# Sixteen gathered row tiles and eight result places in the expert loop of a fused two-layer kernel

## The chip, the cores and the metric

The kernel runs on one core of one Trainium2 chip. The metric is the device time of one execution in microseconds (us), shorter being better. The core has a matrix engine (TensorE, PE in the profile), a vector engine (VectorE, DVE), a scalar engine (ScalarE, ACT), GpSimd (POOL) and a queue that only issues transfers (SyncE, SP). Each works through its own list of instructions in order and waits on semaphores for the others. A transfer (DMA) that an engine issues raises a semaphore by 16 when it has landed. POOL issues the gathers and scatters here, since their row numbers are data.

## The reference

Eight sequences of 128 tokens with 256 features pass through four steps, each added to the running `x`: a long convolution mixed with the context, a mixture of experts (16 experts, 6 chosen, plus a shared part), a recurrence with exponential decay, and a second mixture of experts. The change lies in that last step. Its core:

```python
w_topk, sel = jax.lax.top_k(probs, K)                 # E, K, F = (32, 4, 176), CAP = 128
buf = jnp.zeros((E, CAP + 1, Hq), x.dtype).at[sorted_e, dest].set(x[tok])[:, :CAP]
g = jnp.einsum('ech,ehf->ecf', buf, w_gate)
u = jnp.einsum('ech,ehf->ecf', buf, w_up)
y = jnp.einsum('ecf,efh->ech', jax.nn.silu(g) * u, w_down)
gath = y[sorted_e, jnp.minimum(pos, CAP - 1)]
out = jnp.zeros((T, Hq), x.dtype).at[tok].add(gath * wv[:, None])
```

Each of the 1024 tokens goes to four of 32 experts, and an expert takes up to 128 of them. So an expert's work is one tile of 128 rows by 256 features in, and one tile of the same size out.

## The kernel before, in words

The first mixture of experts, the recurrence and the shared part of the second mixture fill the time up to about 404 us of the span. They are not touched but for the names of three semaphores.

The end of that stretch builds tables: for each of the four choices a one-hot matrix (`OHA`, a piece of a large scratch buffer called `AREA`) is multiplied on TensorE, and VectorE makes from the product, for each expert, the row numbers to fetch (`SRC`), the places to write to (`DST`) and the weights of the rows (`WS`). Then it raises `tables_ok`, and the one-hot matrices are dead.

The expert loop follows, one tile per expert, j = 0 to 31, and the order of each engine's work is written out by hand:

- POOL (lines 805 to 810) issues ten gathers ahead (`GAHEAD`); then for each j the gather of tile j + 10, if there is one, and the scatter of tile j. A gather (L768) writes the tile's 128 rows into one of eight places of `XG` (`GR`); from the ninth on it waits until TensorE has read the tile that was there (`tx`). A scatter (L774) waits until the scaled result is there (`yout`) and writes it to `y_rows` in HBM.
- TensorE, for each j: transposes of the rows of tile j + 1 (L1655, `rows_t`, which waits for the gather), transposes of the hidden values of j - 2 (L1677), the gate and up products of j (L1668), the down product of j - 2 (L1690), which waits for `AT`.
- ScalarE, for each j, in this order: the result of j - 3 scaled into one of four places of `Y` (L956, `result_out`), the hidden values of j - 2 copied to `AT` (L928), the rows of j + 1 rounded (L947), silu of j (L922), the weights of j + 2 rounded (L940). `result_out(j)` waits, from j = 4 on, until the scatter of tile j - 4, which reads the same place, has landed.
- SP loads the experts' weights, two experts' gate and up matrices in one transfer (L696) and four experts' down matrices in one (L692, `load_down(q)`, which waits until the down product of expert 4q - 5 is done).

At the end SP reads `y_rows` back in four parts, by choice: part k of the first three (L718) waits for the scatters up to tile 28 + k, the last (L722, four quarters) for all 32. VectorE and POOL add the parts to `X` (L1508 and L1512, L815 and L817); the first of these adds waits until the parts 0 and 1 are both there. SP writes the sum out (L729).

Each gathered tile and each result place has a semaphore of its own (`gathered[j % GR]`, `scattered[j % RING]`).

Of the kernel before, what the change touches and what calls it, by code (L numbers as in the profile page):

```python
# [16 lines left out]
ALU = mybir.AluOpType  # L17
# [3 lines left out]
P = 128  # L21
NB = 8
C = 256
# [6 lines left out]
E1, K1 = 32, 4  # L30
# [20 lines left out]
UNUSED = 8192.0  # L51
GR = 8
GAHEAD = 10
RING = 4
WR = 4
# [16 lines left out]
def build(nc, x, ctx_t, toep, d_skip, gate0, wall, decay, first, norm_w,  # L72
          gate1, w1_1, w2_1, out):
    stack = ExitStack()
    with stack:
# [365 lines left out]
        s_added = sem("s_added")  # L441
        gathered = [sem(f"gathered{i}") for i in range(GR)]
        scattered = [sem(f"scattered{i}") for i in range(RING)]
        tx = sem("tx"); xgh = sem("xg_hi"); xgl = sem("xg_lo"); gu = sem("gu"); silu = sem("silu")
# [3 lines left out]
        back_last = [sem(f"back_last{i}") for i in range(NB // 2)]  # L448
        v_summed = sem("v_summed"); p_summed = sem("p_summed")
        d_ck = sem("d_ck"); d_square = sem("d_square"); d_onehot_act = sem("d_onehot_act")  # L450
        DT = 6
# [58 lines left out]
        def up_landed(g):  # L510

            return 16 * (g // RAWP + 1 + (g % RAWP >= RAWP - NSC))

        def wait_choice(eng, k):

            if k < K1 - 2:
                eng.wait_ge(back_first, 16 * (K1 - 2))
            else:
                eng.wait_ge(back_next, 16)

        with ExitStack() as sf:
# [44 lines left out]
            XG = AREA[:, 0:GR * C].rearrange("p (g c) -> p g c", g=GR)  # L566
            o = GR * C
            OHA = AREA[:, o:o + 2 * NB * P].rearrange("p (r i t) -> p r i t", r=2, i=NB)
# [22 lines left out]
            def raw_expert(e):  # L591

                return raw_pair(e // 2)[:, e % 2, :, :]
            back = [ROWS[:, q * NB * C:(q + 1) * NB * C].rearrange("p (i c) -> p i c", i=NB) for q in range(3)] + [XG]
            block = sf.enter_context(nc.Block())
# [32 lines left out]
            def _(sp):  # L628
# [86 lines left out]
                for k in range(K1 - 1):  # L715
                    for r in range(RING):
                        sp.wait_ge(scattered[r], 16 * ((E1 - K1 + k + 1 + RING - 1 - r) // RING))
                    sp.dma_start(back[k], yv[k]).then_inc(back_first if k < K1 - 2 else back_next, 16)  # L718
                for r in range(RING):
                    sp.wait_ge(scattered[r], 16 * ((NT1 + RING - 1 - r) // RING))  # L720
                for q in (3, 0, 1, 2):
                    sp.dma_start(back[K1 - 1][:, 2 * q:2 * q + 2, :],  # L722
                                 yv[K1 - 1][:, 2 * q:2 * q + 2, :]).then_inc(back_last[q], 16)
                for q in range(NB // 2):
                    if 2 * q < DT:
                        sp.wait_ge(v_summed, q + 1)
                    else:
                        sp.wait_ge(p_summed, 1)
                    sp.dma_start(out[2 * q:2 * q + 2].rearrange("b p c -> p b c"),  # L729
                                 X[:, 2 * q:2 * q + 2, :]).then_inc(stored, 16)  # L730
# [3 lines left out]
            def _(gp):  # L734
# [30 lines left out]
                def gather(j):  # L765
                    if j >= GR:
                        gp.wait_ge(tx, j - GR + 1)
                    nc.gpsimd.indirect_dma_start(  # L768
                        XG[:, j % GR, :], None, xn_dram,
                        bass.IndirectOffsetOnAxis(ap=SRC[:, j:j + 1], axis=0)).then_inc(gathered[j % GR], 16)  # L770

                def scatter(j):
                    gp.wait_ge(yout, j + 1)
                    nc.gpsimd.indirect_dma_start(  # L774
                        y_dram, bass.IndirectOffsetOnAxis(ap=DST[:, j:j + 1], axis=0),
                        Y[:, j % RING, :], None, bounds_check=K1 * NTOK - 1,
                        oob_is_err=False).then_inc(scattered[j % RING], 16)

# [34 lines left out]
                for k in range(K1 - 1):  # L813
# [3 lines left out]
                nc.gpsimd.tensor_tensor(X[:, DT:, :], X[:, DT:, :], back[K1 - 1][:, DT:, :],  # L817
                                        ALU.add).then_inc(p_summed, 1)

            @block.scalar  # L820
            def _(act):
# [86 lines left out]
                def one_hot_act(k):  # L908

                    act.wait_ge(d_ck, k // 2 + 1)  # L910
                    for i in range(NB):
                        nc.scalar.activation(OHD[:, i, :], IOTA1[:, :], ACT.Square, bias=CK[:, k, i:i + 1],
                                             scale=-1.0).then_inc(d_square, 1)
                    act.wait_ge(d_square, NB * (k // 2 + 1))
                    nc.scalar.activation(flat(OHA[:, 0, :, :]), flat(OHD[:, :, :]), ACT.Relu, bias=ONES[:, 0:1],
                                         scale=-1.0).then_inc(d_onehot_act, 1)
# [34 lines left out]
                def result_out(j):  # L951

                    act.wait_ge(dn, j + 1)
                    if j >= RING:
                        act.wait_ge(scattered[j % RING], 16 * (j // RING))
                    nc.scalar.activation(Y[:, j % RING, :], PS[:, b_dn + j % 2, 0:C], ACT.Copy,  # L956
# [559 lines left out]
            def _(pe):  # L1516
# [120 lines left out]
                def tables(k):  # L1637
# [3 lines left out]
                    else:  # L1641
                        pe.wait_ge(d_onehot_act, k // 2 + 1)
                    for i in range(NB):
# [4 lines left out]
                def rows_t(j):  # L1648
                    pe.wait_ge(gathered[j % GR], 16 * (j // GR + 1))
                    if j >= 2:  # L1650
# [183 lines left out]
```

## Time and profile before

| | |
|---|---|
| Time, median of 3 runs | 520.93 us (518.31 to 520.94) |
| The profiled execution | 523.96 us, its span 522.2 us |
| Mean granted TensorE clock | 0.923 |
| TensorE matmul busy | 430.1 us (82%) |
| VectorE busy | 354.6 us (68%) |
| ScalarE busy | 259.5 us (50%) |
| GpSimd busy | 217.1 us (42%) |
| Gathers, L768 | 32, 1091 ns each |
| Scatters, L774 | 32, 1072 ns each |

All times of the trace count from the start of the span. The span is the profiled execution from its first to its last instruction; the device time lies 1.8 us above it. A row of the timeline gives the start, the duration, the engine, the line and operation, and in square brackets how long the engine had been idle and what ended that. The busy shares are means over the whole span, and the change touches only its last quarter, so it is that stretch that has to be read, and in it which wait ends last.

### The profile page before, as it was taken

What the parts mean: (1) busy time and instruction counts of PE and PEld (TensorE: products, weight loads), DVE (VectorE), ACT (ScalarE), POOL (GpSimd) and SP (SyncE); (2) the same over time, 40 slices, a digit from 0 to 9 for tenths busy, and PEclk for the clock granted to TensorE, in tenths of its full rate; (3) what the DMA queues carried; (4) which work ended last, traced back from release to release, by engine and by line L of the source; (5) the groups of instructions that cost most, each with busy time, mean ns of one, the idle gap of its engine ahead of it and who ended that gap; (6) DMA issues with size and microseconds to landing.
All of it is one profiled execution on the core that took longest, in us unless ns stands there. A gap on an engine that the chain in (4) does not pass through costs nothing.

```text
span 522.2 us, 7109 instructions
## 1 busy us (share of the span) xinstructions
PE 430.1 (82%) x2284; PEld 359.6 (69%) x2284; DVE 354.6 (68%) x613; ACT 259.5 (50%) x471; POOL 217.1 (42%) x211
## 2 busy tenths in 40 slices
PE   0799818999999999999999999396799889988800
PEld 0444308788888888888888888285698778877600
DVE  4799983647878764665977837898965756655244
ACT  1211024544555444589663746953563677776400
POOL 3399821024333341343544450003006477775343
PEclk9999965999999999999999999786899999998855
DMA  8880011199999997686979855139614488754282
GB/s 297 282 309 0 0 28 34 27 374 353 334 338 305 305 317 254 203 242 201 283 243 247 241 171 158 60 114 258 269 56 138 126 286 272 225 167 126 84 302 81
DMA packets 44397, 105.85 MB, mean 203 GB/s; under 512 B 6066, under 2 KB 13371, under 8 KB 43528
## 3 DMA queue, kind: packets, MB, share of 16 engines
q1 hardware_dynamic: 35096, 82.52, 48.5%
q0 software_dynamic: 8400, 22.67, 14.1%
q8 instruction: 19, 0.31, 0.2%
q10 hardware_dynamic: 864, 0.19, 0.2%
q14 instruction: 18, 0.15, 0.1%
HBM read 82.90 MB, written 22.74 MB: 202 GB/s over the span
## 4 chain that ended last, share of the span: by engine, by line
PE 50%; DVE 10%; DMA 9%; ACT 8%; issue 4%; POOL 2%; SPq 1%; DVEq 0%; ACTq 0%; POOLq 0%
PE PS L1545 24%; PE PS L1564 13%; DMA y_rows<-AREA,DST 6%; PE PS L1690 3%; PE PS L1668 3%; PE PS L1644 1%; DVE X L1508 1%; PE PS L1574 1%; POOL AREA L768 1%; DMA WRAW<-in_wall 1%; DMA ROWS<-y_rows 1%; PE PS L1625 1%; DMA MIX<-cw_rows 1%; DVE HLO L1099 1%; ACT HHI L848 1%
## 5 line engine op out<-in xcount | busy, mean ns | idle before, releaser
L1099 DVE TENSOR_TENSOR HLO<-HF,HHI 128x512 fp32r<-128x512 f32 x62 | 67.6, 1090 | 63.9 <-ACT HHI L848 61.8
L1545 PE MATMUL PS<-XHI,WHI 128*128 128x512 f32 x248 | 100.8, 406 | 10.1 <-ACT WHI L827 8.9
L757 POOL TENSOR_TENSOR MIX<-SGF,MIX 128x512 f32<-128x512 f32 x44 | 59.0, 1341 | 108.2 <-ACT SGF L842 66.7
L1545 PE MATMUL PS<-XLO,WHI 128*128 128x512 f32 x248 | 99.6, 402 | 0.0
L1545 PE MATMUL PS<-XHI,WLO 128*128 128x512 f32 x248 | 98.9, 399 | 0.0
L842 ACT ACTIVATE SGF<-PS 128x512 f32<-128x512 f32 x62 | 37.0, 597 | 98.0 <-PE PS L1545 97.9
L1564 PE MATMUL PS<-WHI,HHI 128*128 128x256 f32 x248 | 72.1, 291 | 4.9 <-DVE HLO L1099 4.9
L1564 PE MATMUL PS<-WHI,HLO 128*128 128x256 f32 x248 | 70.8, 285 | 0.0
L1564 PE MATMUL PS<-WLO,HHI 128*128 128x256 f32 x248 | 70.8, 285 | 0.0
L1545 PEld LDWEIGHTS PS<-XHI,WHI 128*128 128x128 f32 x248 | 48.4, 195 | 19.5 <-ACT WHI L827 9.1
L1545 PEld LDWEIGHTS PS<-XHI,WLO 128*128 128x128 f32 x248 | 48.1, 194 | 10.8
L1564 PEld LDWEIGHTS PS<-WHI,HHI 128*128 128x128 f32 x248 | 47.9, 193 | 9.4 <-DVE HLO L1099 7.4
L1545 PEld LDWEIGHTS PS<-XLO,WHI 128*128 128x128 f32 x248 | 48.4, 195 | 8.1
L768 POOL DMA_INDIRECT AREA<-xn_rows,SRC x32 | 34.9, 1091 | 43.6 <-DVEq L1349 32.4
L827 ACT ACTIVATE WHI<-WRAW 128x768 fp32r<-128x768 f32 x62 | 51.7, 836 | 1.4 <-DMA WRAW<-in_wall 1.4
L750 POOL DMA_DIRECT2D WLO<-low_parts x37 | 21.1, 570 | 69.0 <-PE PS L1564 67.9
L1564 PEld LDWEIGHTS PS<-WLO,HHI 128*128 128x128 f32 x248 | 48.1, 194 | 1.8
L1564 PEld LDWEIGHTS PS<-WHI,HLO 128*128 128x128 f32 x248 | 48.0, 194 | 0.0
L848 ACT ACTIVATE HHI<-HF 128x512 fp32r<-128x512 f32 x62 | 38.7, 625 | 14.5 <-DVE HF L1092 14.4
L774 POOL DMA_INDIRECT y_rows<-AREA,DST x32 | 34.3, 1072 | 23.7 <-ACT AREA L956 16.9
L1690 PE MATMUL PS<-MIX,AT 88*128 88x256 f32 x128 | 34.8, 395 | 10.1 <-ACT AT L928 10.1
L311 POOL TENSOR_TENSOR KV<-ROWS 128x1024 f32<-128x1024 f32 x16 | 30.8, 1942 | 16.6 <-PE PS L412 9.1
(210 smaller groups left out, 798.4 us busy)
## 6 DMA issues: line engine op xcount, KB each, us to landing
WRAW<-in_wall SPq DMA_DIRECT2D x62, 384.0 KB, 4.5
WLO<-low_parts POOLq DMA_DIRECT2D x37, 384.0 KB, 4.6
low_parts<-WLO SPq DMA_DIRECT2D x25, 384.0 KB, 4.5
MIX<-in_w SPq DMA_DIRECT2D x8, 704.0 KB
ROWS<-in_w SPq DMA_DIRECT2D x8, 704.0 KB, 7.5
y_rows<-ZR SPq DMA_DIRECT2D x16, 256.0 KB, 8.3
MIX<-cw_rows SPq DMA_DIRECT2D x16, 256.0 KB, 5.5
ROWS<-y_rows SPq DMA_DIRECT2D x3, 1024.0 KB, 5.6
```

The lines of the kernel that those rows point to most:

```text
L311: nc.gpsimd.tensor_tensor(KV[:, h % KVR, :, :, :], c.rearrange("p n (i o) -> p n i o", o=1).broadcast_to([P, KT * NB, HD, HD]), c.rearrang ...
L750: nc.gpsimd.dma_start(WLO[:, n % WLR, :], low_dram[source(n)]).then_inc(low_in[n % WLR], 16)
L757: nc.gpsimd.tensor_tensor(SGW[:, n % 2, :], SGF[:, n % 2, :], CWB[:, x % CWR, :], ALU.mult).then_inc(f_weighted, 1)
L768: nc.gpsimd.indirect_dma_start(XG[:, j % GR, :], None, xn_dram, bass.IndirectOffsetOnAxis(ap=SRC[:, j:j + 1], axis=0)).then_inc(gathered[j ...
L774: nc.gpsimd.indirect_dma_start(y_dram, bass.IndirectOffsetOnAxis(ap=DST[:, j:j + 1], axis=0), Y[:, j % RING, :], None, bounds_check=K1 * N ...
L827: nc.scalar.activation(WHI[:, n % WCH, :], WRAW[:, n % RAW, :], ACT.Copy).then_inc(w_rounded, 1)
L842: nc.scalar.activation(SGF[:, n % 2, :], PS[:, b_gate + n % 2, :], ACT.Silu).then_inc(f_silu, 1)
L848: nc.scalar.activation(HHI[:, n % 3, :], HF[:, n % 2, :], ACT.Copy).then_inc(f_hhi, 1)
L1099: nc.vector.tensor_tensor(HLO[:, n % 3, :], HF[:, n % 2, :], HHI[:, n % 3, :].bitcast(F32), ALU.subtract).then_inc(f_hlo, 1)
L1545: last = nc.tensor.matmul(PS[:, bank, :], low(w, n)[:, col:col + P], a[:, k, half(h), :].rearrange("p b t -> p (b t)"), start=(m == 0), st ...
L1564: last = nc.tensor.matmul(out_, a[:, n % 3, t * P:(t + 1) * P], low(w, n)[:, KT * 2 * P:], start=(c == 0 and t % 2 == 0 and m == 0), stop= ...
L1690: last = nc.tensor.matmul(PS[:, b_dn + j % 2, 0:C], AT[:, j % 2, k, :], W2_1[:, j % WR2, k, :], start=(k == 0), stop=(k == 1))
```

## The change

The gathered tiles get sixteen places, the results eight, and sixteen gathers are issued ahead. The gathered tiles now cover the place of `OHA` too, and `Y` reaches over a scratch buffer that the one-hot matrices were made in (`OHD`). The gathers and the scatters share semaphores by two: gathers 0 and 1 have one, 2 and 3 the next, and so on; scatter 0 stands alone, then come 1 and 2, 3 and 4, to 31 alone. Since one semaphore counts two transfers, whoever waits for one of a pair waits for both. `d_square` and `p_summed` are gone; others that are at rest then take their place.

```diff
-GR = 8
-GAHEAD = 10
-RING = 4
+GR = 16
+GAHEAD = 16
+RING = 8
@@ names of semaphores
-        gathered = [sem(f"gathered{i}") for i in range(GR)]
-        scattered = [sem(f"scattered{i}") for i in range(RING)]
+        gathered = [sem(f"gathered{i}") for i in range(GR // 2)]
+        scattered = [sem(f"scattered{i}") for i in range(RING // 2)]
@@ new
+        def wait_scattered(eng, p):
+
+            eng.wait_ge(scattered[p % (RING // 2)],
+                        32 * (p // (RING // 2) + 1) - 16 * (p % (RING // 2) == 0) - 16 * (p == NT1 // 2))
@@ places in AREA
-            o = GR * C
+            assert GR * C == NB * C + 2 * NB * P
+            o = NB * C
@@ reading back, SP
-                    for r in range(RING):
-                        sp.wait_ge(scattered[r], 16 * ((E1 - K1 + k + 1 + RING - 1 - r) // RING))
+                    for p in range((NT1 - K1) // 2 + 1 - RING // 2 if k == 0 else 0, (NT1 - K1 + k + 1) // 2 + 1):
+                        wait_scattered(sp, p)
@@ gather and scatter, POOL
-                        bass.IndirectOffsetOnAxis(ap=SRC[:, j:j + 1], axis=0)).then_inc(gathered[j % GR], 16)
+                        bass.IndirectOffsetOnAxis(ap=SRC[:, j:j + 1], axis=0)).then_inc(gathered[j // 2 % (GR // 2)], 16)
-                        oob_is_err=False).then_inc(scattered[j % RING], 16)
+                        oob_is_err=False).then_inc(scattered[(j + 1) // 2 % (RING // 2)], 16)
@@ result_out, ScalarE
-                    if j >= RING:
-                        act.wait_ge(scattered[j % RING], 16 * (j // RING))
+                    if j >= RING - 1:
+                        wait_scattered(act, (j - RING + 1) // 2)
@@ rows_t, TensorE
-                    pe.wait_ge(gathered[j % GR], 16 * (j // GR + 1))
+                    pe.wait_ge(gathered[j // 2 % (GR // 2)], 32 * (j // GR + 1))
```

POOL's list where the expert loop begins, of the kernel before. `DMA AREA<-xn_rows` is a gather, `DMA y_rows<-AREA` a scatter, and `x7` means seven such in a row.

```order
L768 DMA AREA<-xn_rows,SRC 128x256 [waits zero_rows,d_rows,tables_ok]
L768 DMA AREA<-xn_rows,SRC 128x256 x7
L768 DMA AREA<-xn_rows,SRC 128x256 [waits tx] x3
L774 DMA y_rows<-AREA,DST 4096x256 [waits yout]
L768 DMA AREA<-xn_rows,SRC 128x256 [waits tx]
L774 DMA y_rows<-AREA,DST 4096x256 [waits yout]
```

Eleven gathers stand ahead of the first scatter, three of them with a wait for TensorE. The same place of the changed kernel:

```order
L773 DMA AREA<-xn_rows,SRC 128x256 [waits zero_rows,d_rows,tables_ok]
L773 DMA AREA<-xn_rows,SRC 128x256 x15
L773 DMA AREA<-xn_rows,SRC 128x256 [waits tx]
L779 DMA y_rows<-AREA,DST 4096x256 [waits yout]
L773 DMA AREA<-xn_rows,SRC 128x256 [waits tx]
L779 DMA y_rows<-AREA,DST 4096x256 [waits yout]
```

Now seventeen gathers stand ahead of the first scatter, and sixteen of them without a wait for TensorE. Fifteen gathers are left between scatters where there were twenty-one, and the last seventeen scatters follow each other. The number of gathers and of scatters is the same.

SP's list at the end, where the results are read back, of the kernel before (`ROWS` and `AREA` are the buffers read into):

```order
L692 DMA MIX<-in_w_1 88x2048 [waits dn] x3
L718 DMA ROWS<-y_rows 128x8x256 [waits scattered2,scattered1,scattered3,scattered0,w_lo]
L718 DMA ROWS<-y_rows 128x8x256 [waits scattered2,scattered3,scattered1,scattered0] x2
L722 DMA AREA<-y_rows 128x2x256 [waits scattered2,scattered3,scattered1,scattered0]
L722 DMA AREA<-y_rows 128x2x256 x3
```

And of the changed kernel:

```order
L698 DMA MIX<-in_w_1 88x2048 [waits dn] x3
L724 DMA ROWS<-y_rows 128x8x256 [waits scattered1,scattered0,scattered2,scattered3,w_lo]
L724 DMA ROWS<-y_rows 128x8x256 [waits scattered0,scattered1,scattered3,scattered2] x2
L727 DMA AREA<-y_rows 128x2x256 [waits scattered0]
L727 DMA AREA<-y_rows 128x2x256 x3
```

The transfers stand in the same order. Part 1 now waits for the pair of the scatters 29 and 30, where it waited for 29; parts 1 and 2 each pass sixteen waits on these four semaphores, where there were four.

## Rows read from the trace of the kernel before

**Rows 1.** Waits, 420 to 522 us: total us, times, longest us

```profile
DVE X L1508 <- DMA ROWS<-y_rows: 12.7, 1, 12.7
ACT AREA L956 <- DMA y_rows<-AREA,DST: 11.1, 5, 2.8
PE PS L1690 <- ACT AT L928: 10.1, 7, 2.3
```

**Rows 2.** Timeline of ScalarE, results scaled: start us, us

```profile
411.89 0.47 ACT L956 ACTIVATE AREA<-PS,WS 128x256 f32<-128x256 f32 x1
...
423.26 0.47 ACT L956 ACTIVATE AREA<-PS,WS 128x256 f32<-128x256 f32 x1
...
428.40 0.47 ACT L956 ACTIVATE AREA<-PS,WS 128x256 f32<-128x256 f32 x1 [2.76 <-DMA y_rows<-AREA,DST]
...
467.95 0.47 ACT L956 ACTIVATE AREA<-PS,WS 128x256 f32<-128x256 f32 x1 [2.58 <-DMA y_rows<-AREA,DST]
...
488.94 0.48 ACT L956 ACTIVATE AREA<-PS,WS 128x256 f32<-128x256 f32 x1 [0.55 <-PE PS L1690]
...
494.92 0.47 ACT L956 ACTIVATE AREA<-PS,WS 128x256 f32<-128x256 f32 x1 [1.22 <-PE PS L1690]
```

**Rows 3.** Timeline of POOL over the gathers and scatters

```profile
393.10 1.06 POOL L768 DMA_INDIRECT AREA<-xn_rows,SRC  x1 [32.40 <-DVEq L1349]
...
402.40 0.95 POOL L768 DMA_INDIRECT AREA<-xn_rows,SRC  x1 [0.30 <-issue]
...
413.17 1.02 POOL L774 DMA_INDIRECT y_rows<-AREA,DST  x1 [4.37 <-ACT AREA L956]
414.50 1.53 POOL L768 DMA_INDIRECT AREA<-xn_rows,SRC  x1 [0.30 <-PE PS L1655]
...
461.95 1.02 POOL L774 DMA_INDIRECT y_rows<-AREA,DST  x1 [0.30 <-issue]
...
473.25 1.02 POOL L774 DMA_INDIRECT y_rows<-AREA,DST  x1 [0.30 <-issue]
```

**Rows 4.** The chain that ended last, in order of time: start us, us

```profile
418.94 9.38 DMA y_rows<-AREA,DST
...
473.25 7.50 DMA y_rows<-AREA,DST
...
483.27 1.76 PE PS L1668 x6
485.04 1.59 PE PS L1690 x4
...
487.07 0.97 PE PS L1668 x6
488.04 0.86 PE PS L1690 x4
...
498.16 5.31 DMA ROWS<-y_rows
```

**Rows 5.** Line L774, all 32 scatters: time from issue to landing

```profile
DMA to landing us min/median/max: 2.3/4.4/9.4
```

**Rows 6.** Timeline of SP, loads of down weights and reads back

```profile
418.68 0.31 SPq L692 DMA_DIRECT2D MIX<-in_w  x1
...
460.68 13.39 SPq L692 DMA_DIRECT2D MIX<-in_w  x2
...
498.16 1.01 SPq L718 DMA_DIRECT2D ROWS<-y_rows  x2
```

**Rows 7.** Line L696, gate and up weights: time from issue to landing

```profile
DMA to landing us min/median/max: 3.8/6.9/9.1
```

**Rows 8.** Busy time by stretch: us each engine, clock, DMA share, GB/s

```profile
415.00:450.00 35.00, 30.62 (x186) 27.74 (x184) 21.50 (x40) 25.27 (x64) 27.68 (x25) 1.00 0.87 268
...
470.00:475.00 5.00, 5.00 (x25) 4.71 (x24) 2.52 (x5) 3.08 (x8) 3.78 (x5) 0.73 0.35 98
...
480.00:485.00 5.00, 3.38 (x15) 3.23 (x16) 1.98 (x4) 3.02 (x8) 1.95 (x2) 0.80 0.14 50
```

More of the change, by code:

```diff
@@ L448, in build @@
         back_last = [sem(f"back_last{i}") for i in range(NB // 2)]
-        v_summed = sem("v_summed"); p_summed = sem("p_summed")
-        d_ck = sem("d_ck"); d_square = sem("d_square"); d_onehot_act = sem("d_onehot_act")
+        v_summed = sem("v_summed")
+        d_ck = sem("d_ck"); d_onehot_act = sem("d_onehot_act")
         DT = 6
@@ L593, in raw_expert @@
                 return raw_pair(e // 2)[:, e % 2, :, :]
-            back = [ROWS[:, q * NB * C:(q + 1) * NB * C].rearrange("p (i c) -> p i c", i=NB) for q in range(3)] + [XG]
+            back = [ROWS[:, q * NB * C:(q + 1) * NB * C].rearrange("p (i c) -> p i c", i=NB) for q in range(3)] + [XG[:, 0:NB, :]]
             block = sf.enter_context(nc.Block())
@@ L715, in _ @@
                 for k in range(K1 - 1):
-                    for r in range(RING):
-                        sp.wait_ge(scattered[r], 16 * ((E1 - K1 + k + 1 + RING - 1 - r) // RING))
+                    for p in range((NT1 - K1) // 2 + 1 - RING // 2 if k == 0 else 0, (NT1 - K1 + k + 1) // 2 + 1):
+                        wait_scattered(sp, p)
                     sp.dma_start(back[k], yv[k]).then_inc(back_first if k < K1 - 2 else back_next, 16)
-                for r in range(RING):
-                    sp.wait_ge(scattered[r], 16 * ((NT1 + RING - 1 - r) // RING))
+                wait_scattered(sp, NT1 // 2)
                 for q in (3, 0, 1, 2):
@@ L727, in _ @@
                     else:
-                        sp.wait_ge(p_summed, 1)
+                        sp.wait_ge(d_plain, NB + 1)
                     sp.dma_start(out[2 * q:2 * q + 2].rearrange("b p c -> p b c"),
@@ L817, in _ @@
                 nc.gpsimd.tensor_tensor(X[:, DT:, :], X[:, DT:, :], back[K1 - 1][:, DT:, :],
-                                        ALU.add).then_inc(p_summed, 1)
+                                        ALU.add).then_inc(d_plain, 1)
             @block.scalar
@@ L912, in one_hot_act @@
                         nc.scalar.activation(OHD[:, i, :], IOTA1[:, :], ACT.Square, bias=CK[:, k, i:i + 1],
-                                             scale=-1.0).then_inc(d_square, 1)
-                    act.wait_ge(d_square, NB * (k // 2 + 1))
+                                             scale=-1.0).then_inc(d_onehot_act, 1)
+                    act.wait_ge(d_onehot_act, (NB + 1) * (k // 2) + NB)
                     nc.scalar.activation(flat(OHA[:, 0, :, :]), flat(OHD[:, :, :]), ACT.Relu, bias=ONES[:, 0:1],
@@ L1641, in tables @@
                     else:
-                        pe.wait_ge(d_onehot_act, k // 2 + 1)
+                        pe.wait_ge(d_onehot_act, (NB + 1) * (k // 2 + 1))
                     for i in range(NB):
```

## The prediction

> **What bounds the kernel now.** I read the waits of the last hundred microseconds first, because the change touches only the expert loop. ScalarE's scaling of a result waits 11.1 us, in five pieces, for scatters, and TensorE's down product waits 10.1 us for ScalarE right behind it [rows 1]. The order on ScalarE explains that: the copy to `AT` for tile j - 2 stands behind the result of j - 3, so a result whose place is not free stops TensorE.
>
> Next the timeline of the results, to see the pace. Result 0 starts at 411.89 and result 5 at 423.26, with no wait between: 2.27 us per tile. Result 6, 5.14 us later, is the first that waits [rows 2]. The loop ends with result 31 at 494.92, and the last three steps, which have no rows to transpose any more, take 5.98 us from result 28 at 488.94 [rows 2].
>
> Then GpSimd, to see why scatters are late. From 414.50 on every gather and scatter follows 0.30 us behind the one before: POOL never rests. Scatter 0 is issued at 413.17, scatter 21 at 473.25 [rows 3]. That is 60.08 us for 21 pairs of a scatter and a gather, 2.86 us a pair, while TensorE needs 2.27 us. So POOL is the slowest engine of the loop, and its scatters fall behind. Scatter 17 goes out at 461.95, when its result is about five us old, lands 6.0 us later, and result 21 starts at 467.95 [rows 2, 3]. The landing adds the rest: median 4.4, at most 9.4 us [rows 5]. The long ones coincide with loads of weights: scatter 2 at 418.94 takes 9.38 us beside the load at 418.68, and scatter 21 takes 7.50 us beside the second of the two loads that begin at 460.68 and end at 474.07 [rows 4, 6].
>
> **The change part by part.** Count scatter and result j as s_j and y_j.
>
> *What the waits cost now.* If nothing waited after y_5, y_28 would start 23 x 2.27 = 52.3 us behind it, at 475.5, and y_31 at 475.5 + 5.98 = 481.5. It starts at 494.92. So 13.4 us lie in the loop to be had. A part of this is lower clock: the six gate and up products of one tile took 1.76 us and its four down products 1.59, against 0.97 and 0.86 two us later, 1.52 us more [rows 4], in a stretch with granted clock 0.80; another stretch, 470 to 475 us, has 0.73 [rows 8] and I charge it 1.3. That leaves 10.6 us for the five waits, 11.1 by the waits less what is caught up behind each.
>
> *Six more gathers ahead.* POOL's start stays at 393.10. Eight gathers bring it to 402.40, 1.33 us each, and undisturbed ones follow at 1.25 (0.95 + 0.30) [rows 3]. It waited 4.37 us for result 0 before s_0. Seventeen gathers at 1.25 to 1.33 end between 414.4 and 415.7; I take s_0 at 415.0, against 413.17. The six gathers cost nothing more, since POOL's 4.37 us of waiting hides most of them. In exchange six pairs lose their gather.
>
> *When the scatters go out.* s_j at 415.0 + 2.86 j up to j = 15 (457.9); behind that scatters alone, 1.32 us apart (1.02 + 0.30), or a little more [rows 3]. The results would come at y_j = 411.9 + 2.27 j. At s_15 POOL is 11.9 us behind y_15 (446.0), so the lag grows beyond what it was. It shrinks by some 0.9 us a tile from then on and is gone at about tile 28; the end of the loop waits for TensorE, as now.
>
> *Eight places.* y_j needs s_(j-8) landed for even j; with pairs, odd j needs s_(j-7). The odd ones decide. Time from issue of s_(j-7) to y_j:
>
> j = 9: 11.6; j = 15 (s_8 at 437.9): 8.1; j = 17 (s_10 at 443.6): 6.9; j = 19: 5.7; j = 21 (s_14 at 455.0, y_21 at 459.6): 4.6; j = 23 (s_16 at 459.2): 4.9; j = 25: 6.6, and growing.
>
> Against this stand landings of 2.3 to 9.4 us. The down weights for the next experts are now asked for when y_15 and y_19 are out, at 446 and 455.2, so s_14 goes out beside a load. The nearest rows are s_17 at 461.95 behind the load at 460.68 (6.0 us) and s_21 (7.50) [rows 3, 4, 6]. That makes 1.4 to 2.9 us of waiting at tile 21. s_8 beside two loads, at 7.5 to 9.4, makes 0 to 1.3 us at tile 15, which then counts against the 2.9, because one delay shifts all later results. I take 2.1 us in all. Ends: nothing, if s_14 lands in 4.4 us; 4.8 with the longest landing.
>
> The Trainium skill's page "DMA: Bandwidth & Descriptors", section "Anatomy of one DMA", puts a transfer issued by GpSimd at some 2.0 us plus the bytes over 436 GB/s, which for a tile of 131 KB would be, as an estimate, 2.3 us. Row and rule agree for the quickest scatter (2.3) and for no more than that; by the rule nothing would wait, and the loop would give back all of its waits. The same page, section "Issuing engines are not separate DMA queues", says that all issuers share the same 16 DMA engines, and that is the rule that speaks against this change: places do not make the engines faster. Here the trace agrees, with the long landings beside weight loads.
>
> *Gathers in pairs.* `rows_t(j)` for even j now waits for a gather that follows its own by 1.3 us before the loop and by 2.86 in it. Gather 1 goes out 1.3 us behind gather 0 at 393.10, some 17 us before result 0 [rows 2, 3]; gather 31 goes out ahead of s_15, at 456.6, and is wanted near 476. Nothing; if POOL were 15 us later it would begin to cost.
>
> *The clock.* Two of the five waits were followed by a drop, 2.8 us together (above), three were not. With one wait left I keep 0.7 us of the 2.8. Ends: 0 and 2.8.
>
> *The end.* Part 1 is read once s_30 has landed, no longer s_29. At 498.16 two reads go out 0.6 us apart [rows 6], the second of which had waited for s_30, so s_30 landed at most 0.6 us behind s_29. VectorE's first add, which ended a wait of 12.7 us [rows 1] and heads the tail, waits for this read [rows 4]. Sixteen waits instead of four on SP are passed while s_30 is awaited. 0.4 us, ends 0 and 1.5.
>
> *Sum.* 13.4 - 2.1 - 0.7 - 0.4 = 10.2 us. The profiled execution would take 523.96 - 10.2 = 513.8; the runs have a median of 520.93, 3.0 below it, and give 510.7.
>
> **The rivals.**
>
> *No wait left.* The ring of eight covers everything: 13.4 - 0.4 = 13.0 us, 507.9. For it: at every tile but 19 to 23 the ring leaves more than 6 us. Against it: 4.6 us is about the median landing, and s_14 meets a load.
>
> *GpSimd gets slower.* Some instructions take 1.5 us where others take 1.0, as the gather at 414.50 does [rows 3]. If these became as frequent as the others (a pair 3.3 us), s_14 would go out at 461.2 and with 7.5 us hold y_21 back by 9.1: 13.4 - 9.1 - 0.7 - 0.4 = 3.2 us, 517.7. For it: the transfers are squeezed together and the DMA engines are at 0.87 already [rows 8]. Against it: there are fewer pairs than before, and 2.86 us is a mean over 60 us that holds crowded stretches and quiet ones.
>
> *Weights late.* Down weights are asked for four tiles ahead of their use, some 10.2 us after the change (four and a half tiles at 2.27). Gate and up weights of the same size land in 9.1 us at most [rows 7]. The same loads pressed from 35 us (415 to 450) into 30, with 5% fewer bytes of gathers and scatters, ask 0.87 x 35 x 0.95 / 30 = 0.97 of the DMA engines instead of 0.87 [rows 8]. If three loads came 2.5 us late each: 10.2 - 7.5 = 2.7, 518.2. Against it: no wait for weights stands in the waits now.
>
> *Slower: the clock.* TensorE at its lower level (1.2 GHz) pays 1.52 us more on the products of one tile, 1.9 with its transposes [rows 4]. A TensorE that no longer rests in the loop might be granted less. From seven tiles on the gain is gone; with ten, 19 us are lost, less the 10.2: 529.5. Against it: it ran at 1.00 over 415 to 450 us [rows 8]. The Trainium skill, "TensorE: Matmul & The Clock Gate", section "Part 1: The HAM clock gate", has it the other way round, activity releasing the throttle and idleness restoring it; by that the two drops go with the waits, and the sum gains 0.7.
>
> *Nothing happens*, because the paired semaphores or the late scatters hold as much as four places did: 521.
>
> **How the numbers follow.** Forecast 0.60, no wait left 0.15, GpSimd slower 0.12, weights late 0.05, clock 0.04, nothing 0.04. The forecast's own range is 508 to 514. Leaving out two in ten and mindful that the runs before spread over 2.6 us, the range is 506.5 to 517.5. What one can tell from no change is about 0.5%, 2.6 us: faster 0.90 (the first three, most of the late weights), same 0.06, slower 0.04.
>
> **What would show it.** In the changed profile: s_0 near 415, sixteen gathers without a wait ahead of it; s_15 near 458, and scatters 1.3 to 1.5 us apart behind; results 2.27 us apart up to tile 14; ScalarE's wait for scatters down from 11.1 to 1 to 4 us, all at odd tiles 15 to 23; result 31 near 484; VectorE's first add in the tail some 9 us behind it, as now. Wrong would be: a pair far from 2.86 us, a wait of TensorE's down product for weights, a clock under 0.9 in the loop, or waits that stay near 11 us.

## The result, and the profile after

The changed kernel took 517.63 us, median of 20 runs, and the kernel before beside it 521.48 (20 runs). The ratio is 0.9909, with a 95% interval of 0.9883 to 0.9934. Four further comparisons gave 0.9882, 0.9863, 0.9855 and 0.9874. Over all runs the mean is 522.7 us for the kernel before (128 runs) and 516.9 us for the changed one (46 runs): 5.8 us faster, or 1.1%. The ratios here and below are to the kernel before, timed beside, and leave out runs more than 1.5% above the fastest of their kernel; the changed kernel's second profile and the fourth of the kernel before are of such runs. The prediction said 10.2 us, 2.0%, and a time of 510.7; 517.63 lies just above its range of 506.5 to 517.5. It was wrong in size, and right in sign and in what bounds the loop. The step that failed is the waiting left in the loop, 2.1 us forecast and 4.0 measured, since it rested on a slack of 8.1 us at result 15 that was 5.7 to 6.7; the tail added 1.5 us where 0.4 was put.

The first profile of the changed kernel has a span of 513.2 us and a device time of 515.27 us. Its waits in the expert loop (total, times, longest) answer to [rows 1]:

```profile
DVE X L1513 <- DMA ROWS<-y_rows: 13.8, 1, 13.8
...
PE PS L1695 <- ACT AT L933: 5.0, 4, 2.5
ACT AREA L961 <- DMA y_rows<-AREA,DST: 4.7, 2, 2.9
```

ScalarE's wait for scatters fell from 11.1 to 4.7 us and from five times to two; TensorE's wait behind it halved; VectorE's wait at the tail grew by 1.1 us. The timeline of ScalarE shows where the two are; it answers to [rows 2]:

```profile
410.93 0.47 ACT L961 ACTIVATE AREA<-PS,WS 128x256 f32<-128x256 f32 x1
...
442.80 0.46 ACT L961 ACTIVATE AREA<-PS,WS 128x256 f32<-128x256 f32 x1
...
446.95 0.47 ACT L961 ACTIVATE AREA<-PS,WS 128x256 f32<-128x256 f32 x1 [1.78 <-DMA y_rows<-AREA,DST]
...
454.25 0.47 ACT L961 ACTIVATE AREA<-PS,WS 128x256 f32<-128x256 f32 x1 [2.93 <-DMA y_rows<-AREA,DST]
...
485.13 0.47 ACT L961 ACTIVATE AREA<-PS,WS 128x256 f32<-128x256 f32 x1 [1.40 <-PE PS L1695]
```

Results 0 to 14 come at 2.28 us each (410.93 to 442.80), then result 15 waits and result 17 waits, and from there to the end no result waits for a scatter. The loop, from result 0 to result 31, takes 74.2 us where it took 83.0. GpSimd's timeline, answering to [rows 3]:

```profile
392.14 1.05 POOL L773 DMA_INDIRECT AREA<-xn_rows,SRC  x1 [32.53 <-DVEq L1354]
...
415.35 1.03 POOL L779 DMA_INDIRECT y_rows<-AREA,DST  x1 [0.30 <-issue]
...
436.19 1.69 POOL L779 DMA_INDIRECT y_rows<-AREA,DST  x1 [0.30 <-issue]
...
439.47 1.02 POOL L779 DMA_INDIRECT y_rows<-AREA,DST  x1 [0.30 <-issue]
...
445.31 1.68 POOL L779 DMA_INDIRECT y_rows<-AREA,DST  x1 [0.30 <-issue]
...
459.54 1.02 POOL L779 DMA_INDIRECT y_rows<-AREA,DST  x1 [0.31 <-issue]
```

Scatter 0 is at 415.35 and scatter 15 at 459.54: 2.95 us a pair, and 3.00 over the first ten (445.31). Scatters 8 (439.47) and 10 (445.31) are those that results 15 and 17 waited for. SP's loads stand right beside them, of down weights (L698) and of gate and up weights (L702):

```profile
435.93 0.31 SPq L698 DMA_DIRECT2D MIX<-in_w  x1
437.02 0.38 SPq L702 DMA_DIRECT2D WRAW<-in_w  x1
445.04 22.83 SPq L698 DMA_DIRECT2D MIX<-in_w  x3
```

The load at 437.02 landed after 13.6 us. The longest landing of such a load is 12.9 to 17.6 us in the five profiles of the changed kernel and 9.1 to 10.7 in the four of the kernel before: the same transfers, pressed together, take longer.

Some of GpSimd's instructions take 1.7 us where others take 1.0, and VectorE's timeline shows which:

```profile
436.10 0.89 DVE L1359 TENSOR_TENSOR WLO<-WRAW,WHI 128x704 fp32r<-128x704 f32 x1 [0.34 <-ACT WHI L945]
...
445.21 0.89 DVE L1359 TENSOR_TENSOR WLO<-W,WHI 128x704 fp32r<-128x704 f32 x1 [0.34 <-ACT WHI L945]
```

This is the subtraction that makes the low parts of an expert's gate and up weights, one for each tile. Scatter 7 began at 436.19, inside the first of them, and ended 0.89 us behind its end; scatter 10, at 445.31, inside the second. In the seventeen profiles of this document 194 of the 1088 gathers and scatters took 1.2 us or more. Every one of them began while this subtraction was running, and ended 0.8 to 0.9 us behind it. So each of them waits for VectorE, as far as coincidence can show it; no experiment moved the subtraction. Where TensorE does not wait, the subtractions come every 2.28 us and GpSimd falls into step with them: scatters 7 and 10 lie 9.12 us apart, three pairs in the time of four tiles.

Each kernel was profiled more than once, and the parts of the span can be set against each other. Result 0 says how long the stretch ahead of the loop took, which both kernels share; the tail is the span less the time of result 31.

| profile | result 0 at | loop | tail | first VectorE add behind result 31 |
|---|---|---|---|---|
| before, first | 411.9 | 83.0 | 27.3 | 8.7 |
| before, second | 411.0 | 82.7 | 26.0 | 7.4 |
| before, third | 409.2 | 82.6 | 26.3 | 7.6 |
| before, fourth | 417.7 | 82.1 | 26.6 | 8.0 |
| changed, first | 410.9 | 74.2 | 28.1 | 9.5 |
| changed, second | 417.6 | 75.3 | 27.3 | 8.8 |
| changed, third | 414.4 | 73.4 | 28.2 | 9.6 |
| changed, fourth | 411.1 | 73.8 | 28.2 | 9.6 |
| changed, fifth | 414.3 | 72.9 | 28.0 | 9.4 |

On the mean the loop gains 82.6 - 73.9 = 8.7 us and the tail loses 28.0 - 26.5 = 1.5 us, so 7.2 us. Result 0 wanders over 8.5 us with no change of code: in the two latest ones (417.6, 417.7) the granted clock from 340 to 400 us was 0.76, in the changed kernel's fifth (414.3) 0.77, in the others 0.85 to 0.91. In these profiles it comes 1.2 us later in the changed kernel on the mean, so the whole spans differ by 6.0 us.

### The profile page after: what moved, and what is told of

It is laid out like the page before. It is cut to its first block, busy times and chain, and to the rows that moved or that the text cites. A ratio compares the mean times of both kernels' runs of the same rounds, so it can differ in the third digit from the quotient of the medians.

```text
span 513.2 us, 7116 instructions
## 1 busy us (share of the span) xinstructions
PE 424.0 (83%) x2284; PEld 355.3 (69%) x2284; DVE 353.6 (69%) x613; ACT 259.0 (50%) x471; POOL 219.2 (43%) x211
## 4 chain that ended last, share of the span: by engine, by line
PE 56%; DVE 10%; ACT 8%; DMA 5%; issue 3%; SPq 2%; DVEq 0%; POOL 0%; ACTq 0%; POOLq 0%
PE PS L1550 25%; PE PS L1569 14%; PE PS L1673 5%; PE PS L1695 5%; DMA y_rows<-AREA,DST 2%; PE PS L1649 1%; DVE X L1513 1%; PE PS L1579 1%; DMA MIX<-cw_rows 1%; DMA ROWS<-y_rows 1%; PE PS L1630 1%; PE PS L1660 1%; PE PS L1682 1%; DVE HLO L1104 1%; DVE ROWS L168 1%
## 5 line engine op out<-in xcount | busy, mean ns | idle before, releaser
L1104 DVE TENSOR_TENSOR HLO<-HF,HHI 128x512 fp32r<-128x512 f32 x62 | 66.2, 1069 | 62.7 <-ACT HHI L853 60.6
L1550 PEld LDWEIGHTS PS<-XHI,WLO 128*128 128x128 f32 x248 | 47.8, 193 | 10.7
L779 POOL DMA_INDIRECT y_rows<-AREA,DST x32 | 37.2, 1162 | 14.0 <-issue 8.3
L1695 PE MATMUL PS<-MIX,AT 88*128 88x256 f32 x128 | 33.4, 383 | 5.0 <-ACT AT L933 5.0
```

What stands on the lines that cost most here:

```text
L779: nc.gpsimd.indirect_dma_start(y_dram, bass.IndirectOffsetOnAxis(ap=DST[:, j:j + 1], axis=0), Y[:, j % RING, :], None, bounds_check=K1 * N ...
L1104: nc.vector.tensor_tensor(HLO[:, n % 3, :], HF[:, n % 2, :], HHI[:, n % 3, :].bitcast(F32), ALU.subtract).then_inc(f_hlo, 1)
L1550: last = nc.tensor.matmul(PS[:, bank, :], low(w, n)[:, col:col + P], a[:, k, half(h), :].rearrange("p b t -> p (b t)"), start=(m == 0), st ...
L1695: last = nc.tensor.matmul(PS[:, b_dn + j % 2, 0:C], AT[:, j % 2, k, :], W2_1[:, j % WR2, k, :], start=(k == 0), stop=(k == 1))
```

## The experiments

**Both kernels again, for the loop and the noise.** The kernel before, unchanged:

> The kernel before, unchanged, timed against itself. Theory A: the profiled execution that the prediction was made from (523.96 us) waited and slowed more in its expert loop than most do; its loop, from result 0 to result 31, took 83.0 us. Then this profile shows a shorter loop, 77 to 81 us, and a span of 516 to 520 us. Theory B: the loop is always about 83 us, and the gain of the change is given back elsewhere; then the loop is 82 to 84 us here too. Ratio of the times 1.000 by both, within 0.4%.

Measured: 523.68 us, ratio 1.0035 (0.9999 to 1.0071); loop 82.7, tail 26.0, waits for scatters 10.7 us. Theory A said 77 to 81 us and falls; theory B's loop is right. The changed kernel beside it:

> The changed kernel once more. Ratio of the times 0.991 by both theories. Theory A: its loop takes 74 to 76 us as in the first profile (74.2), with waits for scatters of 3 to 6 us, and the stretches ahead of the loop and behind it are those of the kernel before to 1 us. Theory B: the loop is 74 us, but the stretch ahead of it or the tail is 3 to 5 us longer than in the kernel before.

Measured: 515.8 us, ratio 0.9882 (0.9842 to 0.9923); loop 75.3, one wait of 3.1 us at result 15, and a lower clock behind it (0.71 from 455 to 460 us). Result 0 came at 417.6 here, 5.7 us later than in the first profile of before, as theory B has it; but the kernel before does the same in its fourth profile (417.7), and the tail carries no 3 to 5 us in any profile of the table. More of the same followed, all quoted here together:

> The changed kernel a third time, beside the next three. Ratio 0.989 to 0.991 as in the two comparisons so far. Theory A (the loop is shorter by less in most executions than in the two profiles of it, 74.2 and 75.3 us): this profile has a loop of 76 to 78 us. Theory B (the loop is shorter by 8 us in nearly all executions, and the rest is given back by the stretch ahead of it, which took 409.6 to 417.6 us in six profiles): loop 74 to 76 us. Theory C: neither; the stretch ahead varies by chance, and the mean gain is that of the loop less 1 us in the tail.

> The kernel before, for another profile. In two profiles its loop took 83.0 and 82.7 us and its tail 27.3 and 26.0 us; the changed kernel had loops of 74.2, 75.3 and 73.4 us and tails of 28.1, 27.3 and 28.2 us. That is 7.3 us, and the timed difference is 5.4 us. Theory A (the two profiles of before were on the long side): loop 79 to 81.5 us here. Theory C (chance in the stretch ahead of the loop): loop 82 to 84 us.

> As the run beside it, the same kernel again: theory A 79 to 81.5 us in the loop, theory C 82 to 84 us.

> The changed kernel for a fourth profile. Loop 73.4 to 75.3 us as in the three so far by theory C, with the two waits at results 15 and 17; above 76 us by the theory that its profiles were on the short side.

> The changed kernel beside the other two. Ratio 0.987 to 0.991; loop 73.4 to 75.3 us, tail 27.3 to 28.2 us, result 0 anywhere from 409 to 418 us. If the gain in the loop (8.4 us over four profiles each) less the tail (1.4) is all there is, the mean difference to the kernel before should come out near 7 rather than near the 5.6 us of the runs so far.

Measured, in this order: ratio 0.9863 (0.9806 to 0.992), 1.0022 (0.9986 to 1.0058), 1.0021 (0.9971 to 1.0071), 0.9855 (0.9801 to 0.991) and 0.9874 (0.9818 to 0.993). The loops are those of the table, so theory C holds for the loop: both kernels have a narrow one, 82.1 to 83.0 us and 72.9 to 75.3 us. The first profile of before had not been an unlucky loop.

**Eight places alone, sixteen gathers alone.** The first is the changed kernel with the old gathers:

```diff
-GR = 16
-GAHEAD = 16
+GR = 8
+GAHEAD = 10
```

> The changed kernel with eight gathered tiles and ten gathers ahead as before, and eight result places with paired semaphores. If the result places carry the gain: ratio 0.990 to 0.993, waits for scatters 4 to 8 us in the profile (scatter 15 goes out some 2 us earlier but there are six more pairs behind it, so scatter 21 stands near 473 and the results 27 and 29 may wait too). If the six gathers ahead carry half: ratio 0.994 to 0.997.

Measured: 520.04 us, ratio 0.9947 (0.9908 to 0.9987); loop 76.9, no wait for a scatter. But TensorE's transposes now wait for gathers, as the timeline of TensorE in this kernel shows:

```profile
437.40 0.44 PE L1659 MATMUL PS<-IDENT,AREA 128*128 128x128 f32 x2 [0.60 <-DMA AREA<-xn_rows,SRC]
444.74 0.44 PE L1659 MATMUL PS<-IDENT,AREA 128*128 128x128 f32 x2 [2.57 <-DMA AREA<-xn_rows,SRC]
```

With a third such wait that makes 4.6 us. Neither theory named it. GpSimd is late in both of its duties, and once results no longer wait for scatters, rows wait for gathers. The other half, on the kernel before (here too the gathers share semaphores by two):

```diff
-GR = 8
-GAHEAD = 10
+GR = 16
+GAHEAD = 16
```

> The kernel before with sixteen gathered tiles and sixteen gathers ahead (gathers in pairs), four result places with a semaphore each. The places decide: scatter 0 goes out at 415 rather than 413, and with four places every scatter must land within some 9 us of its result, so the waits stay or grow to 12 to 16 us: ratio 1.000 to 1.006. If the gathers ahead carry half the gain: ratio 0.994 to 0.997.

Measured: 521.5 us, ratio 1.0019 (0.998 to 1.0058), no gain. Its profile waits 8.0 us for scatters in six pieces and has a loop of 77.9 us, less than the expectation of growing waits and less than fits a ratio of one; result 0 at 414.0 takes 1.5 us of that back. I can't say why the 12 times don't show the shorter loop of the one profile. By the times, the two halves alone give 3.2 us (519.5, mean of 12) and 0.8 us (521.9), and the whole change 5.8. That the whole is worth more than the sum of its halves is within the noise, which is some 1.1 us on this difference. What the traces do show is that with the eight places alone rows wait for gathers, and that with sixteen gathers ahead as well they don't.

**What makes the remaining waits: the pairs.** A semaphore for each result place, and the gathers in fours, since there were no semaphores left (SP's waits in the tail follow suit):

```diff
-        gathered = [sem(f"gathered{i}") for i in range(GR // 2)]
-        scattered = [sem(f"scattered{i}") for i in range(RING // 2)]
+        gathered = [sem(f"gathered{i}") for i in range(GR // 4)]
+        scattered = [sem(f"scattered{i}") for i in range(RING)]
...
-                    if j >= RING - 1:
-                        wait_scattered(act, (j - RING + 1) // 2)
+                    if j >= RING:
+                        act.wait_ge(scattered[j % RING], 16 * (j // RING))
```

> The changed kernel with a semaphore for each result place (and gathers in fours to make room), so that result j waits for scatter j-8 and never for j-7. In the profile of the changed kernel scatter 10 landed at 454.2 and held result 17, scatter 8 at 446.9 held result 15. If the pairing is the cause of these waits: result 15 and 17 go through, result 18 waits up to 2.3 us, waits for scatters 0 to 2.5 us instead of 3 to 5, loop 72 to 73 us, and the tail is shorter by up to 1 us: ratio 0.984 to 0.987. If GpSimd's lag alone is the cause: as the changed kernel, 0.989 to 0.991.

Measured: 513.53 us, ratio 0.9797 (0.9732 to 0.9862). The waits at results 15 and 17 are gone, result 18 waits 0.8 us and result 21 1.3, 2.1 us in all; loop 71.4, tail 26.0. By this profile the pairing held results 15 and 17. Again, with the changed kernel beside it:

> The kernel with a semaphore for each result place once more, beside the changed kernel: 513.2 us in its first six runs against 516.6. If the pairs cost what the profiles show (loop 2.8 us, tail 1.9 us): 3 to 5 us below the changed kernel, loop 71 to 72.5 us, tail 26 to 26.5 us. If that difference was chance: below it by 0 to 2 us.

Measured: 515.37 us, ratio 0.9856 (0.9787 to 0.9925), against 515.19 of the changed kernel beside it: no difference this time. Over 12 runs the mean is 514.3, and 515.9 for the 12 runs of the changed kernel beside them, 516.9 for all 46 of them; with a standard error of 1 us or more this is a gain of 1.6 to 2.6 us that I hold likely and not shown. The profile has a loop of 75.0 us, not the 71 to 72.5 of the expectation, and tells why: no wait for scatters at all, but

```profile
443.04 1.40 PE L1696 MATMUL PS<-MIX,AT 88*128 88x256 f32 x4 [2.14 <-issue]
...
454.82 1.10 PE L1696 MATMUL PS<-MIX,AT 88*128 88x256 f32 x4 [0.84 <-issue]
```

Both are down products, of tiles 12 and 16, the first to use a new load of down weights. These loads leave no landing record in the traces, so the profile says "issue". The busy times by stretch of the same kernel and SP's load:

```profile
435.00:440.00 5.00, 5.00 (x34) 4.69 (x33) 3.63 (x7) 4.36 (x13) 4.09 (x4) 1.00 0.99 278
440.00:445.00 5.00, 2.86 (x15) 2.25 (x13) 2.23 (x4) 2.08 (x6) 4.09 (x4) 0.87 0.99 304
445.00:450.00 5.00, 5.00 (x26) 4.76 (x25) 2.27 (x5) 3.24 (x9) 3.78 (x5) 0.79 0.84 240
```

```profile
430.41 0.31 SPq L698 DMA_DIRECT2D MIX<-in_w  x1
```

The load was issued at 430.41 and its first product started at 443.04, 12.6 us later, with the DMA engines at 0.99; then the clock fell. That is the prediction's rival of late weights. It is read from the place and the missing record, not from a landing. The gate and up weights of the same size, which do leave a record, took up to 19.3 us to land in this profile.

**What makes them: GpSimd's lag.** The changed kernel with the gathers behind the first sixteen spread, two for three scatters:

```diff
-                for j in range(NT1):
-                    if j + GAHEAD < NT1:
-                        gather(j + GAHEAD)
+                due = GAHEAD
+                for j in range(NT1):
+                    if j % 3 != 2 and due < NT1:
+                        gather(due)
+                        due += 1
```

> The changed kernel with its last fifteen gathers issued two for every three scatters instead of one for one, so that scatter 8 goes out some 4.5 us earlier and scatter 10 too. If GpSimd's lag is the cause of what waits are left: no wait for a scatter, loop 70 to 71.5 us (28 steps of 2.27 and 6.0), ratio 0.980 to 0.985. If the landing beside weight loads decides: a wait of 1 to 3 us stays, ratio 0.986 to 0.990. If late gathers hold TensorE: a new wait of the transposes for gathers, ratio above 0.989.

Measured: 515.42 us, ratio 0.986 (0.9806 to 0.9914); loop 72.2, against 70 to 71.5 expected. No wait for a scatter is left, so the lag is a cause, as the pairing is: either remedy takes the waits at results 15 and 17 away. The new wait is there too, 2.1 us of TensorE for a gather at 470. The changed kernel beside it took 516.78 us, so the times alone do not tell the two apart. Both remedies together, four gathers for five scatters:

> The changed kernel with a semaphore for each result place (gathers in fours) and the last gathers issued four for every five scatters. With a semaphore each the loop took 71.4 us with waits at results 18 and 21; gathers spread two for three took away the waits for scatters before result 23 but made TensorE wait 2.1 us for a gather. If both effects add: waits for scatters 0 to 1 us, none for gathers, loop 70 to 71.5 us, ratio 0.977 to 0.981 against 0.980 of the first alone. If the gathers in fours come too late for tile 28: a wait for a gather of 1 to 4 us, ratio 0.981 to 0.985.

Measured: 513.63 us, ratio 0.9814 (0.977 to 0.9857), as the first alone. No scatter held anything, but the gathers in fours did:

```profile
473.81 0.69 PE L1663 MATMUL PS<-IDENT,AREA 128*128 128x128 f32 x2 [5.00 <-DMA AREA<-xn_rows,SRC]
```

The last four gathers, of which TensorE must have all, cost 5.0 us at tile 28, more than the 1 to 4 expected, and a lower clock behind it (0.57 from 470 to 475 us); loop 76.8.

**What makes them: the landings.** The changed kernel without the loads of down weights in the loop; the later experts multiply by down weights of earlier ones, so the output is not the reference's:

```diff
-                    if g % 2 == 0 and g > RAWP:
-                        load_down((g - RAWP) // 2 + 1)
-                for q in range(5, E1 // 4):
-                    load_down(q)
...
-                    pe.wait_ge(ring_w2[q % 2], 16 * (q // 2 + 1))
+                    pe.wait_ge(ring_w2[q % 2], 16)
```

> The changed kernel without the six loads of down weights in the expert loop (the products use the first eight experts' down weights again, so the output is another). If the long landings (7.4 to 8.9 us for scatters 7, 8 and 10) come from these loads: landings of at most 6 us, waits for scatters 0 to 1 us, loop 70 to 71.5 us. If they come from GpSimd's queue or from the gate and up loads: long landings and the waits stay, loop 73 to 75 us.

Measured: 513.43 us, ratio 0.9832 (0.9755 to 0.9909). From issue to landing all scatters of the changed kernel took (first profile)

```profile
DMA to landing us min/median/max: 2.4/4.7/8.9
```

and those of this kernel

```profile
DMA to landing us min/median/max: 2.4/2.5/5.7
```

Loop 71.6, one wait of 1.6 us at result 21, where the prediction had put the worst place. The long landings come with the loads of down weights. GpSimd is no faster for it: scatter 0 at 414.82 and scatter 15 at 460.16 make 3.02 us a pair, so its pace is not that of the DMA engines. It is the step with VectorE's subtractions that was shown above: 10 of the 30 instructions from scatter 0 to scatter 15 are long ones here, 8 in the first profile of the changed kernel, 7 in that of the kernel before. The estimate of 2.3 us for 131 KB that the prediction made from the Trainium skill ("DMA: Bandwidth & Descriptors", "Anatomy of one DMA") is met here by the median, 2.5; beside the loads it is not. The section "Issuing engines are not separate DMA queues" of that page says that transfers of all issuers interleave on the same 16 engines, and the trace agrees with it: median 4.7 us with the loads.

**The tail.** The changed kernel with a semaphore of its own for scatter 29:

```diff
-                    for p in range((NT1 - K1) // 2 + 1 - RING // 2 if k == 0 else 0, (NT1 - K1 + k + 1) // 2 + 1):
+                    for p in range((NT1 - K1) // 2 + 1 - RING // 2, (NT1 - K1) // 2 + 1):
                         wait_scattered(sp, p)
+                    if k:
+                        sp.wait_ge(own29, 16)
+                    if k == 2:
+                        sp.wait_ge(scattered[3], 112)
...
-                        oob_is_err=False).then_inc(scattered[(j + 1) // 2 % (RING // 2)], 16)
+                        oob_is_err=False).then_inc(own29 if j == 29 else scattered[(j + 1) // 2 % (RING // 2)], 16)
```

> The changed kernel with a semaphore for scatter 29 alone, so that the second read back no longer waits for scatter 30. In the profiles of the changed kernel scatter 30 landed some 3.8 us behind result 31 and released that read; with single semaphores scatter 29 released it at -0.2 to +0.8 us. If this wait costs the tail its 1.4 us: tail (result 31 to the end of the span) 26.0 to 26.7 us in place of 27.3 to 28.2, loop 73.4 to 75.3 us with the waits at 15 and 17 as before, time 1 to 1.5 us below the changed kernel beside it. If the tail is long for another reason: tail 27.5 to 28.2 us and the same time.

Measured: 515.48 us, ratio 0.9873 (0.9817 to 0.9929), tail 27.1 us, between the two expectations. The changed kernel beside it took 515.19 us, so no gain shows in the times, where 1 to 1.5 us were expected. This profile also waits for late down weights, 3.5 us at tile 16, and its loop is 77.1 us. The second read went out earlier as expected, but took longer. The chain of waits of the changed kernel (first profile) has

```profile
488.94 5.59 DMA ROWS<-y_rows
```

of the kernel before, third profile,

```profile
489.16 2.47 DMA y_rows<-AREA,DST
...
491.69 7.70 DMA ROWS<-y_rows
```

and of this one

```profile
492.58 2.45 DMA y_rows<-AREA,DST
495.11 8.62 DMA ROWS<-y_rows
```

Results 31 were at 485.13, 491.84 and 495.26. So the read goes out 3.8 us behind result 31 in the changed kernel, 0.2 ahead of it in the kernel before and 0.2 ahead here; then it takes 5.6, 7.7 and 8.6 us, because the last scatters and the first read are still moving. That the traffic lengthens the read is my reading of these three, not tested by itself. The tail of the changed kernel is 1.5 us longer on the mean of the profiles (28.0 against 26.5); the one profile with this wait undone gets 0.8 of it back (27.1). The three profiles with a semaphore for each place, which also pass fewer waits, have tails of 26.0, 26.1 and 26.2 us.

## Why the prediction was wrong in size, step by step

*What bounds the loop.* Right. GpSimd never rests from the first gather to the catching up, scatters go out late, and results wait for landings. Spreading the gathers took all waits for scatters away.

*What there was to be had, 13.4 us.* From one profile; over four the loop is 82.6 us instead of 83.0, so 13.0 us above the 69.6 that a loop without waits takes by the prediction's steps. The profile was a fair sample here.

*Scatter 0 at 415.0.* It was 415.35, but the first gather (392.14) and result 0 (410.93) both came 1 us earlier than in the profile of before. From the first gather to scatter 0 the prediction had 21.9 us and the five profiles have 22.5 to 23.2: 0.6 to 1.3 us too little.

*2.86 us a pair.* Too little: 2.95 over 15 pairs, 3.00 over the first ten, 3.02 without the loads. The mean was taken from a loop in which TensorE waited, and held to be fixed. But GpSimd keeps step with VectorE's subtractions, and when TensorE no longer waits these come closer together and hold it more often. At scatter 8 the difference is 1.6 us (439.47 instead of 437.9), the late scatter 0 included.

*Waiting left, 2.1 us.* This is the step that failed. The waits were 4.7, 3.1, 4.1, 4.7 and 3.6 us in the five profiles, 4.0 on the mean, and with its clock drops the loop stays 4.3 us above 69.6, where 2.1 and 0.7 were allowed. The place was wrong as well: results 15 and 17, not 21. What was wrong about result 15 is its slack. The prediction had scatter 8 go out 26.0 us behind result 0, for the two reasons just given it went out 27.5 to 28.6 us behind, and so the slack was 5.7 to 6.7 us instead of 8.1. Scatter 8 landed after 7.4, 9.8, 8.8, 7.2 and 8.6 us, near the 7.5 to 9.4 that had been put for it. With 8.1 us of slack result 15 would have waited 1.7 us at most and in two of the profiles not at all; it waited 1.6 to 3.1. For scatter 10, with a slack of 6.9 us, nothing long had been put, although the load for result 15 goes out at just that time; in the first profile it took 8.9 us.

*The pairs.* "The odd ones decide" was right; the profiles with single semaphores show it.

*The clock, 0.7 us of 2.8 kept.* Right in kind: the loop of the changed kernel ran at a granted 1.00 in four of five profiles, against 0.94 to 0.96 before. In the remaining one, the second, one wait of 3.1 us was followed by 0.71. The slower rival, a clock that falls because TensorE no longer rests, did not appear. The Trainium skill, "TensorE: Matmul & The Clock Gate", "Part 1: The HAM clock gate", says activity releases the throttle; the traces agree: the drops in the loops all follow a wait of TensorE, as the 0.71 does.

*The tail, 0.4 us.* It was 1.5. The step took scatter 30 to land at most 0.6 us behind scatter 29, because the reads of that one profile went out 0.6 us apart [rows 6]. There scatter 29 had landed late, after 5.86 us; the other three profiles of before have 2.9, 2.5 and 4.7. In the two with the short ones scatter 29 frees the read before scatter 30 has even landed, and waiting for 30 costs nearly four us, of which the faster read gives back about half.

*From the profiled execution to the median.* With the terms as measured the loop and tail give 7.2 us, and the timed runs 5.8 (standard error 0.5). The five comparisons give 4.7, 6.2, 7.2, 7.6 and 6.6 us by their ratios, so the first is the lowest and the others lie about 7. Of the remaining 1.4 us the stretch ahead of the loop accounts for 1.2 in the profiles; that this is chance and not the change is not shown. Another part may be waits for late weights, which no profile of the changed kernel has but two of its variants do (3.0 and 3.5 us). I can't divide them: this stays open. The absolute time missed by 6.9 us: 0.6 because twenty runs of before have a median of 521.48 and not 520.93, and the rest because the medians of the first comparison lie only 3.9 us apart.

*The rivals.* "No wait left" holds for none of the five profiles. "GpSimd slower" is half true: 0.1 us a pair, not 0.4. "Weights late" got 0.05 and was underrated: it took loads to land in 9.1 us at most, and in the first profile of the changed kernel they took up to 13.6. The DMA share of 0.97 that it worked out for 30 us (the product is 0.96) was 0.94 from 415 to 445 us in the changed kernel, but 0.98 over ten of them:

```profile
430.00:440.00 10.00, 10.00 (x62) 9.33 (x62) 7.24 (x15) 8.40 (x23) 7.87 (x8) 1.00 0.98 298
```

The kernel before has 0.88 there, and 0.99 only for five of these. In the rival of the clock the sum is 529.7 and not 529.5; nothing hangs on it.

## What to carry to other kernels

More buffers between two engines move a wait and don't make the slower engine faster: with the results freed, the rows waited, and with both freed, in two of the variants, the weights. So add up each engine's and the DMA's load over the compressed stretch before counting a wait as gained, and when a transfer's landing decides, take for each place the landing beside whatever else is issued at that moment, the long value at the earliest narrow place. Count a slack from the slower engine's own start and pace in the new kernel, and ask what sets that pace: here it was a third engine, and it slowed when the loop got faster. Semaphores shared by two transfers cost a step of the slower engine at every second place, and at the end of a program, where nothing hides it, more than the one landing seen in a profile may suggest.

## What the runs showed of the hardware

A scatter of 128 rows of 1 KB lands in 2.4 us when only small traffic is beside it and in up to 10.1 us (second profile of before) beside loads of 704 KB. All 194 gathers and scatters on GpSimd that took 1.2 to 1.7 us, where the others take 1.0, had begun inside a running VectorE subtraction of 128x704 and ended 0.8 to 0.9 us behind it, whether or not the loads of down weights were there. A load of 704 KB landed in 3.8 to 10.7 us in the kernel before and in up to 17.6 us in the changed one, whose DMA engines were at 0.98 for ten us; by the place of a wait, one was not usable for 12.6 us with the DMA engines at 0.99. And the same program's stretch ahead of the loop differed by 8.5 us from one execution to the next, which is more than the change brought: a single profile of each kernel would have said 8.7 us here (523.96 and 515.27) where the runs say 5.8.
